# Preparing the next token tile ahead of the current tile's projections in the k/v stage

**Profiler page.** The page is one execution under the profiler, slowest core; times in us unless marked ns, Lnnn a source line. Parts: engine busy times, 40 slices in busy tenths (PEclk is TensorE's granted clock), DMA queues, the critical chain, the costliest instruction groups (busy, mean ns, idle before and its releaser), DMA issues.

```text
span 6767.0 us, 58362 instructions; the slowest of 8 cores (6718.7 to 6767.0 us)
## 1 busy us (share of the span) xinstructions
PE 2653.4 (39%) x10905; PEld 1136.0 (17%) x11098; DVE 3879.9 (57%) x8760; ACT 2053.0 (30%) x4067; POOL 3.2 (0%) x13
## 2 busy tenths in 40 slices
PE   0066446644033031277003555522222222233399
PEld 0022212221011010133001222211111111111133
DVE  0500330033677867722996777758888888877422
ACT  0134223422223223222223344323333333333211
POOL 0000000000000000000000000000000000000000
PEclk9987667767566565688556777766666555655597
DMA  9410011001311111100113222231111110111354
GB/s 106 134 41 23 26 44 33 25 28 41 86 35 35 45 35 44 35 26 36 39 43 95 84 92 91 84 83 44 44 44 44 44 44 33 40 44 44 80 190 163
DMA packets 227699, 396.08 MB, mean 59 GB/s; under 512 B 147861, under 2 KB 147989, under 8 KB 217626
## 3 DMA queue, kind: packets, MB, share of 16 engines
q1 hardware_dynamic: 226778, 375.57, 17.2%
q0 software_dynamic: 576, 16.78, 2.2%
HBM read 246.44 MB, written 145.33 MB: 58 GB/s over the span
## 4 chain that ended last, share of the span: by engine, by line
PE 33%; issue 26%; DVE 21%; ACT 11%; SPq 5%; DMA 4%; DVEq 1%; ACTq 0%
PE gps L1086 5%; PE ups L1140 5%; PE kvg_ps L395 4%; PE d_ps L1242 4%; PE c1ps L930 3%; SPq L195 2%; PE c2ps L958 2%; PE q_ps L446 2%; PE prA L594 2%; DVE gld L1152 1%; DMA xa<-x 1%; PE xp4t L1172 1%; PE prB L594 1%; ACT hqf L1178 1%; ACT qb_s L702 1%
## 5 line engine op out<-in xcount | busy, mean ns | idle before, releaser
L1172 PE MATMUL xp4t<-ident_b,hq 128*128 128x128 bf16 x704 | 179.5, 262 | 1305.3 <-ACT hqf L1178 1256.2
L364 DVE SCALAR_TENSOR_TENSOR xn<-xn,rstd_all,rep_s 128x1024 bf16<-128x1024 f32 x32 | 41.1, 1285 | 663.4 <-ACT xn L353 663.4
L1140 PE MATMUL ups<-wquT,xqu 128*128 128x512 bf16 (+1 forms) x1504 | 365.2, 411 | 84.7 <-DMA xqu<-xqT_h 40.8
L910 PE MATMUL xp2t<-ident_b,xn 128*128 128x128 bf16 x256 | 65.2, 266 | 828.7 <-DVE xn L898 429.2
L1086 PE MATMUL gps<-wqgT,xqf 128*128 128x512 bf16 (+1 forms) x1504 | 365.4, 411 | 31.7 <-ACT xqf L1075 31.7
L1068 PE MATMUL xp3t<-ident_b,xq 128*128 128x128 bf16 x256 | 67.9, 265 | 768.0 <-DVE xq L735 739.0
L1242 PE MATMUL d_ps<-wqdT,hln 128*128 128x512 bf16 x1379 | 340.7, 411 | 60.9 <-DMA hln<-hqT_h 55.2
L696 ACT ACTIVATE qb_sgn<-qb_u 128x704 f32<-128x704 f32 x128 | 101.0, 790 | 839.0 <-DVE qb_u L689 837.9
L1152 DVE TENSOR_TENSOR gld<-gld,up 128x2816 f32<-128x2816 f32 x32 | 99.0, 3092 | 386.7 <-ACT up L1149 386.7
L395 PE MATMUL kvg_ps<-qkvT,fmsup 128*128 128x512 bf16 x992 | 302.1, 473 | 29.5 <-ACT fmsup L379 24.9
L1172 PEld LDWEIGHTS xp4t<-ident_b,hq 128*128 128x128 bf16 x704 | 73.0, 104 | 1409.9 <-issue 1408.9
(11 more groups left out here) (243 smaller groups left out, 6760.5 us busy)
## 6 DMA issues: line engine op xcount, KB each, us to landing
xa<-x SPq DMA_DIRECT2D x160, 512.0 KB, 4.1
gate_h<-gate SPq DMA_DIRECT2D x32, 1408.0 KB, 5.7
gld<-gate_h SPq DMA_DIRECT2D x32, 1408.0 KB, 6.7
hqT_h<-hqf SPq DMA_DIRECT2D x32, 704.0 KB, 3.8
hln<-hqT_h SPq DMA_DIRECT2D x32, 704.0 KB, 5.3
out<-otl SPq DMA_DIRECT2D x32, 512.0 KB, 3.0
winw<-L_ffn_w_gate SPq DMA_DIRECT2D x22, 512.0 KB, 3.4
winw<-L_ffn_w_up SPq DMA_DIRECT2D x22, 512.0 KB, 3.5
```

Of the source, the lines that this page charges most:

```text
L1140: S.add("pe", lambda pe, b=b, ic=ic, cgo=cgo, cgw=cgw, cgi=cgi: pe.matmul(u_ps[cgi % 4][:, 0:cgw], xqu[b][:, P * ic:P * (ic + 1)], wquT[:, ...
L1172: S.add("pe", lambda pe, b=b, ic=ic: pe.transpose(xp4_ps[ic % 2], hq[b][:, P * ic:P * (ic + 1)], ident_b[:]), waits=tw, inc="PE", ev="a2_t ...
```

**Old kernel.**

- time, two runs: 6766.77 and 6887.46 us, median 6827.11 us
- profiled execution: 6768.58 us, span of core 2 6767.0 us
- spans of the 8 cores: 6718.7 to 6767.0 us
- PE busy: 2653.4 us (39%)
- DVE busy: 3879.9 us (57%)
- ACT busy: 2053.0 us (30%)
- mean granted TensorE clock, core 2: 0.679
- 1040 to 1380 us (stage A, second sequence): PE busy 237.51, DVE 19.18, ACT 136.15 us; clock 0.78

**Task.**

```python
xn = _layernorm(x, axis=-1)                       # x is (16, 2048, 1024)
# _L0_attn_ref:
xn = _rmsnorm(xn, scale1)
qkv = jnp.einsum('bnc,fc->bnf', xn, qkv_w)        # 1024 -> 3072
qkv = qkv.reshape(B, N, 3, h, d).transpose(2, 0, 3, 1, 4)
q, k, v = (qkv[0], qkv[1], qkv[2])
phi = lambda t: jnp.exp(-0.5 * t * t)
q, k = (phi(q), phi(k))
kv = jnp.einsum('bhnd,bhne->bhde', k, v)
# then: attention output, projection, MLP, feed-forward branch
return x + s * g
```

**Patch.** The load, the layernorm on ACT and the second norm on DVE of a tile become a function. It is called for the first tile ahead of the loop, and inside the loop for tile t+1 between the transposes of tile t with their copies and the k/v matmuls of tile t. Waits and buffers are the same.

```diff
-                    for tt in range(16):
-                        t = t0 + tt
+                    def a_part1(t):
+                        tt_ = t - t0
                         b = t % 2
-                        sp = tt % 4
-                        sup = fm_sup[(tt // 4) % 2]
                         ldw = [S.gev("a_xn%d" % (t - 2), "SC")]
...
                         S.add("sy", lambda sy, t=t, b=b: sy.dma_start(
                             out=xa[b][:], in_=g["x"][P * t:P * (t + 1), :]),
                             waits=ldw, inc="XA%d" % b, ev="a_x%d" % t)
...
-                        if sp == 0:
+                        if tt_ % 4 == 0:
                             xw.append(S.gev("a_q%d_7" % (t - 5), "PE"))
                         S.add("v", lambda v, t=t, b=b: v.scalar_tensor_tensor(
                             xn1_t[b][:], xn_t[b][:], rstd1_all[:, t:t + 1], reps["s1"][:],
                             op.mult, op.mult),
                             waits=xw, inc="V", ev="a_xn1%d" % t)
+
+                    a_part1(t0)
+                    for tt in range(16):
+                        t = t0 + tt
+                        b = t % 2
+                        sp = tt % 4
+                        sup = fm_sup[(tt // 4) % 2]
                         for ic in range(8):
                             tw = ["a_xn1%d" % t]
...
                                 waits=["a_tp%d_%d" % (t, ic)], inc="SC",
                                 ev="a_fme%d_%d" % (t, ic))
+                        if tt < 15:
+                            a_part1(t + 1)
                         for gg in range(4):
```

More of the change, by code:

```diff
@@ L347, in build @@
                             ldw.append("stats_done")
-                        if seq == 1 and tt < 2:
-                            ldw.append(S.gev("c_xn%d" % (t0 - 2 + tt), "SC"))
+                        if seq == 1 and tt_ < 2:
+                            ldw.append(S.gev("c_xn%d" % (t0 - 2 + tt_), "SC"))
                         S.add("sy", lambda sy, t=t, b=b: sy.dma_start(
```

**Estimate beforehand.** Stage A was taken as a serial chain in each tile, with PE waiting for the norms on ACT and DVE. Shorter waits save 70 us, the clock term little: from 6768.6 us to 6697 us, range 6640 to 6750.

**Outcome.** Run time went down by 1.8%.

The time went from 6778.12 us (median of 10 runs) to 6722.78 us (median of 11). The ratio of after to before is 0.9815, with a 95% interval of 0.9766 to 0.9863; that is 1.85% less, and the interval reaches to both sides of 2%. The two medians alone are only 0.8% apart; the ratio leaves out executions in which one half of the chip ran at a lower clock and took longer. The profiled execution took 6628.18 us (6768.58 before).

A forecast was written before the change was run, and what follows sets the result against it.

The forecast's parts named there:

- The main cause: Stage A: PE idles 2.07 us before a tile's first transpose while that tile is normed on ACT, then DVE.
- The size of that term: Stage A boundaries: 12 x 2.07 + 3 x 3.36 us (behind q) = 34.9 us a sequence, 70 us for both.
- the clock term: Stage A: clock falls to 0.50 in the pause, returns some 5.5 us into the k/v matmuls; expected to change little.
- a clock that holds: Stage A, clock not falling: about 2.8 us more saved a tile, 84 us over 30 tiles, time near 6615 us.
- The feared loss: Last 15 matmuls of each tile at 1.2 GHz: 95 us lost against 70 gained, 6793 us; over 2% slower: 0.03.

**Why the time fell by more than was predicted.**

The prediction was 70 us less, to 6697 us (6768.6 less 70 is 6698.6; the difference has no weight), and a range of 6640 to 6750. The median after, 6722.78 us, lies in the range. The profiled execution, from whose counterpart the forecast was counted down, took 6628.18 us, 140 us less and below the range. So the time itself is a hit with some luck, and the parts of the sum say more.

**The main cause was right: a pause ahead of the transposes that the next tile's norms had filled.** The prediction said that PE waits 2.07 us at each ordinary boundary for the norms on ACT and DVE, and that a norm issued a tile earlier takes this off the chain. On the same core (core 5) the 30 boundaries between tiles had 76.2 us of idle time that this norm ended, and none after the change. The stretch from the first to the last k/v matmul became 109.5 us shorter, the whole core 107.2 us faster. When the norm on DVE was made to wait for the tile's last kv matmul again, between ordinary tiles, with everything else as after, 64.0 us of the gain were gone.

**The size of that term was nearly right.** The prediction had 12 x 2.07 us + 3 x 3.36 us a sequence, 70 us for both. Measured, a boundary was worth a little more. The first transpose even starts 0.16 us before the modelled end of the last kv matmul, so an ordinary boundary gave 2.23 us. Behind the q matmuls the idle time went from 4.38 to -0.16 us, but the eight transposes took 1.08 us longer, since their copies wait for phi(q): 3.46 us net. The sum is 2 x (12 x 2.23 + 3 x 3.46) = 74 us. In the 24 ordinary tiles the way from the first transpose to the first k/v matmul also shrank, from 84.2 to 80.8 us.

**The step that failed was the clock term.** The prediction said that the shorter pause would still let the clock fall, "so that this term changes little". The first half is true and the conclusion is not. The clock still fell in nearly every tile, but later, at the end of the transposes, and it came back sooner after the k/v matmuls had begun: an ordinary group of 32 took 8.75 us instead of 9.80 us (medians of core 5), where 7.07 us is a group at full clock all through. All 1024 took 275.8 us instead of 306.1 us, so the term was worth 30.3 us, not about zero. 74 + 3 + 30 = 107 us, close to the 109.5 us measured.

**That the clock term hangs on the pause was shown from both sides.** With the old order kept and the pause filled by matmuls that nothing reads, the k/v matmuls went from 306.1 to 254.6 us and the stretch became 55.2 us shorter with no part of the chain removed. With the new order and about 1 us of pause put back between ordinary tiles, 24.5 us of pause came back and 18.2 us of slower matmuls with them. The forecast that a clock that holds would save some 84 us more was near its true size: with matmuls in all of PE's waits the k/v matmuls took 226.4 us, 79.7 us less than before, though the change itself gets only 30 us of that.

**The feared loss did not come.** The prediction's way to a slower kernel was that the denser order leaves the last 15 matmuls of each group at 1.2 GHz. The median of a k/v matmul stayed at 379 ns, that of full clock. Only the six groups behind q matmuls went a little that way, from 9.12 to 9.41 us in the median of core 5 and from 54.9 to 55.4 us in the sum; the 24 ordinary ones went from 232.7 to 202.7 us.

**A clock lost in every tile.** Before the change no k/v group of any core ran at full clock all through, and those of core 5 took 306.1 us for matmuls that take 226.4 us at full clock. The Trainium skill, in "TensorE: Matmul & The Clock Gate", "HAM oscillation — how this bites in real kernels", describes a loop that loses the clock in a wait in every pass and pays for it each time. The trace agrees, though its wait is for ACT and DVE, where the page's is for a DMA. After the change PE was modelled busy for 0.46 of 0.75 us among the transposes, with waits for their copies between them, and the clock fell at their end; with two matmuls added behind each pair of transposes (three behind the last), and four in the wait for v, it stayed at full through 31 of the 32 k/v groups. The same page, in "Part 4: PE-mode transpose", says that a transpose does not count as busy for the clock in the way that a matmul does. The trace fits this but does not show it: no run here parts the transposes from the waits between them.

**What is left.** The ratio of 0.9815 stands for 125 us of 6778, and its interval for 93 to 159 us, so the 109 us of the two stages fit it. In the profiled executions the slowest core improved by 140 us (from core 2 at 6767.0 us to core 5 at 6626.6 us). Core 2 itself became 154.7 us faster, 114.7 us of it in the stretch from the first to the last k/v matmul, where its clock before was at 0.81 for 65 us of stage A, and 40 us outside it; its granted clock before was 0.679 where that of core 5 was 0.691. No run here shows whether the change has any part in those 40 us.

**What to carry to other kernels.**

When a stage is a chain from tile to tile, look at what starts the next tile and at where it stands in its engine's list: putting one norm of 1.24 us ahead of the evacuations in ACT's list, and with it the one of 1.28 us on DVE, took 76 us of waits off TensorE. Then price the pause twice, once as idle time and once by what the matmuls behind it lose at half clock: here 76 us and 30 us. Where part of a group of matmuls runs at half clock, as here, the cause can lie in the waits ahead of the group, and a run that fills these waits with unused matmuls shows whether it does, and how much it costs.

**What the runs showed of the hardware that was not expected.**

- A pause on TensorE of about 1 us more in 24 tiles cost 44.1 us, nearly twice its own length, and another 0.78 us only 19.9 us more (k/v spans 889.4, 933.5 and 953.4 us): the k/v matmuls took 18.2 us more with the first part, and 0.4 us more with the second (0.4 to 4.7 us on cores 4 to 7).
- Unused matmuls made the stage faster. 13 of them in each tile, 119.1 us of busy time, shortened the k/v span by 42.4 us, and the whole of core 5 from 6626.6 to 6589.7 us.
- The clock held through the whole k/v group in 4 of 32 tiles of core 5 after the change, with nothing added (in 1 to 4 on every core; in none of any core before). The timeline of core 5 after has one such group, all 32 matmuls in 7.07 us behind an ordinary boundary:

```profile
1241.33 0.45 PE L381 MATMUL xpt<-ident_b,xn 128*128 128x128 bf16 x2 [0.27 <-ACT fmsup L384]
1242.49 7.07 PE L402 MATMUL kvg_ps<-qkvT,fmsup 128*128 128x512 bf16 x32 [0.71 <-ACT fmsup L384]
```

The same waits stand ahead of this group as ahead of those that take 8.75 us. So something besides the length of these waits decides whether the clock falls. The tile's place in time is a candidate; no run here varied it alone, and it stays open.
